# Layer 9: where the direct terms of the state sums are made, and in which banks two of them gather

## The diff under test

A function `pe_direct` makes one direct term. Three of them (second half's quarter 0, first half's quarters 0 and 1) are made after the last transposes in front of the scans and ahead of the inflow of item 0, each behind the `gated` signal that frees its bank. Three more (second half's quarter 1, first half's quarters 2 and 3) follow between the inflows of items 0 and 1. In the second half quarters 0 and 1 gather in banks 6 and 7 in place of banks 0 and 1 (`sum_bank`), and `dve_gated_out` reads them there. Quarters 2 and 3 of the second half keep their direct term in the loop, behind the reading of the first half's sum. The wait for `gated` 4 moves ahead of the inflow of item 0. The number of matmuls is the same.

```diff
--- before.py
+++ after.py
@@ -4208,16 +4208,22 @@
                     t = tp(e, banks[4 + i % 2][:, tok(b)], self.dBT[:, q % 2, b, tok(c)])
                 t.then_inc(T.xin.sem, 1)
 
+            def sum_bank(self, n, c):
+
+                return banks[6 + c] if n and c < 2 else banks[c]
+
+            def pe_direct(self, e, n, c):
+                e.wait_ge(*self.T.diagonal.at(1))
+                e.mm(self.sum_bank(n, c), self.D[:, c, :], self.u[n][:, c, :], True, False)
+
             def pe_sum(self, e, i):
                 T = self.T
                 n, (nn, c) = i // 64, divmod(i % 64, 4)
-                if nn == 0:
-                    e.wait_ge(*T.diagonal.at(1))
-                    if n:
-                        e.wait_ge(*T.gatedout.at(c + 1))
-                    e.mm(banks[c], self.D[:, c, :], self.u[n][:, c, :], True, False)
+                if n and nn == 0 and c >= 2:
+                    e.wait_ge(*T.gatedout.at(c + 1))
+                    self.pe_direct(e, n, c)
                 e.wait_ge(*T.seen.at(i + 1))
-                e.mm(banks[c], ident, self.H[i % 4], False, nn == 15).then_inc(T.summedup.sem, 1)
+                e.mm(self.sum_bank(n, c), ident, self.H[i % 4], False, nn == 15).then_inc(T.summedup.sem, 1)
 
             def pe_gate(self, e, m, k):
                 T, n = self.T, m // 4
@@ -4282,10 +4288,19 @@
                 for c in range(4):
                     e.wait_ge(*T.ducopied.at(c + 1))
                     self.pe_turn_fed(e, 4 + c, banks[2 + c])
+                e.wait_ge(*T.gated.at(1))
+                self.pe_direct(e, 1, 0)
+                e.wait_ge(*T.gated.at(2))
+                self.pe_direct(e, 0, 0)
+                e.wait_ge(*T.gated.at(3))
+                self.pe_direct(e, 0, 1)
+                e.wait_ge(*T.gated.at(4))
                 e.wait_ge(*T.ducopied.at(7))
                 self.pe_inflow(e, 0)
+                self.pe_direct(e, 1, 1)
+                self.pe_direct(e, 0, 2)
+                self.pe_direct(e, 0, 3)
                 e.wait_ge(*T.ducopied.at(8))
-                e.wait_ge(*T.gated.at(4))
                 for i in range(130):
                     if i + 1 < 128:
                         self.pe_inflow(e, i + 1)
@@ -4342,7 +4357,7 @@
                 T = self.T
                 e.wait_ge(*T.summedup.at(64 * n + 61 + c))
                 e.wait_ge(*T.gated.at(4 * n + c + 1))
-                e.tt(self.g[n][:, c, :], banks[c], self.g[n][:, c, :], ALU.mult).then_inc(T.gatedout.sem, 1)
+                e.tt(self.g[n][:, c, :], self.sum_bank(n, c), self.g[n][:, c, :], ALU.mult).then_inc(T.gatedout.sem, 1)
 
             def dve_out(self, e, b):
                 e.wait_ge(*self.T.wout.at(b + 1))
```

## The program it belongs to

```python
hidden, gate = split(x @ in_proj_w)              # 512 and 512 channels
u  = silu(causal_conv4(hidden) + conv_b)
dt, B, C = split(u @ x_proj_w, [128, 16, 16])    # each is RMS-normalised
dt = softplus(dt @ dt_proj_w + dt_proj_b)
s_t = exp(dt_t * A) * s_(t-1) + dt_t * u_t * B_t # 512 channels x 16 states
y_t = sum over the 16 states of s_t * C_t
y   = (y + u * D_param) * silu(gate)             # u * D_param: the direct term
x   = layernorm(x + y @ out_proj_w)
```

## Where the time went without the edit

| | |
|---|---|
| median of 3 runs | 1818.9 us (1818.53 to 1822.46) |
| the profiled execution's own time | 1828.98 us |
| its span in the profile | 1827.2 us |
| mean granted TensorE clock, share of full speed | 0.944 |
| TensorE busy with matmuls (PE) | 1644.9 us, 90% |
| VectorE busy (DVE) | 1163.4 us, 64% |
| ScalarE busy (ACT) | 927.0 us, 51% |
| GpSimd busy (POOL) | 686.1 us, 38% |
| the 128 scans of layer 9 | begin at 1520.5 (first) to 1693.1 (last) |

### Profiler output for the unedited kernel

The page is one execution under the profiler, slowest core; times in us unless marked ns, Lnnn a source line. Parts: engine busy times, 40 slices in busy tenths (PEclk is TensorE's granted clock), DMA queues, the critical chain, the costliest instruction groups (busy, mean ns, idle before and its releaser), DMA issues. The chain is left out here.

```text
span 1827.2 us, 29616 instructions
## 1 busy us (share of the span) xinstructions
PE 1644.9 (90%) x9892; PEld 1216.7 (67%) x9908; DVE 1163.4 (64%) x3187; ACT 927.0 (51%) x2344; POOL 686.1 (38%) x870
## 2 busy tenths in 40 slices
PE   7998999899999989866999789887899898999997
PEld 6886677678888864435888546664567554555686
DVE  4455667657777774655555464883455557999866
ACT  3212778445555557742433106641344289999342
POOL 1113212223333341333333244456333225999412
PEclk9999989999999998987999999978999998999999
DMA  6002610275490005015333440002433501111021
GB/s 244 30 30 70 123 29 2 99 243 185 157 295 1 1 23 255 28 42 172 112 112 94 151 163 1 1 22 84 144 101 100 200 19 47 52 47 47 1 71 47
DMA packets 52536, 166.52 MB, mean 91 GB/s; under 512 B 8473, under 2 KB 29721, under 8 KB 48002
## 3 DMA queue, kind: packets, MB, share of 16 engines
q1 hardware_dynamic: 39570, 131.80, 21.5%
q0 software_dynamic: 10080, 24.69, 4.2%
q10 hardware_dynamic: 2736, 8.13, 1.5%
HBM read 135.62 MB, written 64.79 MB: 110 GB/s over the span
## 5 line engine op out<-in xcount | busy, mean ns | idle before, releaser
L201 PE MATMUL ps<-R 128*128 128x512 f32 (+4 forms) x1824 | 321.1, 342 | 19.9 <-ACT AR L1601 9.7
L204 ACT ACTIVATE AR<-AR 128x128 f32<-128x128 f32 (+3 forms) x547 | 267.0, 557 | 132.3 <-DVE AR L218 94.1
L201 PEld LDWEIGHTS ps<-R 128*128 128x128 f32 (+1 forms) x1824 | 256.7, 194 | 70.4 <-issue 14.7
L326 PEld LDWEIGHTS ps<-cf,AR 128*128 128x128 f32 (+1 forms) x1134 | 140.7, 144 | 127.3 <-issue 60.0
L326 PE MATMUL ps<-cf,AR 128*128 128x128 f32 (+1 forms) x1134 | 200.1, 286 | 20.1 <-DVE AR L207 7.0
L201 PE MATMUL ps<-AR 64*128 64x128 f32 (+6 forms) x1374 | 210.3, 323 | 8.4 <-DVE AR L207 4.8
L201 PE MATMUL ps<-W,AR 128*128 128x256 f32 (+3 forms) x1184 | 197.4, 344 | 7.9 <-ACT AR L1619 7.9
L201 PEld LDWEIGHTS ps<-AR 128*128 128x128 f32 (+2 forms) x1374 | 156.8, 188 | 37.5 <-issue 24.0
L201 PEld LDWEIGHTS ps<-W,AR 128*128 128x128 f32 (+2 forms) x1184 | 150.1, 160 | 36.2 <-issue 17.6
L221 DVE TENSOR_TENSOR_SCAN AR<-AR,ps 128x512 f32<-128x512 f32 x128 | 155.6, 1220 | 21.2 <-PE ps L326 7.4
L207 POOL TENSOR_TENSOR AR<-AR,CR 128x512 f32<-128x512 f32 x128 | 162.9, 1277 | 15.7 <-DVE AR L221 13.6
(11 more groups left out here) (283 smaller groups left out, 3007.7 us busy)
## 6 DMA issues: line engine op xcount, KB each, us to landing
xs<-in_zero SPq DMA_DIRECT2D x33, 1060.0 KB, 33.0
Y<-xs SPq DMA_DIRECT2D x110, 132.5 KB
W<-in_wts SPq DMA_DIRECT2D x4, 2048.0 KB, 8.1
CR<-shd SPq DMA_DIRECT2D x32, 256.0 KB, 3.1
W<-in_wts SPq DMA_DIRECT2D x5, 1280.0 KB, 7.4
WL<-in_gl SPq DMA_DIRECT2D x3, 2048.0 KB, 12.2
AR<-in_gs SPq DMA_DIRECT2D x1, 6144.0 KB, 31.5
W<-zs SPq DMA_DIRECT2D x12, 512.0 KB, 6.9
```

The source lines that it names most:

```text
L201: return self.e.matmul(o, l, r, start=start, stop=stop, skip_group_check=True)
L204: return self.e.activation(o, i, f, bias=bias, scale=scale)
L326: return e.e.transpose(o, i, ident[0:n, 0:n])
```

## Forecast, written ahead of the run

The prediction took TensorE to set the pace of the scans. Gains of 2.0 us at their start and 1.4 us at the change of halves sum to 3.4 us, giving 1815.5 us, between 1812.5 and 1819.0 us.

## Timing with the edit

New time over old: 0.9971, so close to no change.

| | before | after |
|---|---|---|
| median of 20 runs | 1818.72 us (1811.41 to 1832.35) | 1813.87 us (1808.07 to 1820.91) |
| ratio after to before | | 0.9971, 95% interval 0.9958 to 0.9984 |
| the profiled execution's own time | 1828.98 us | 1814.33 us |
| its span in the profile | 1827.2 us | 1812.5 us |

The ratio means about 5.3 us less, between 2.9 and 7.6 us. The two spans differ by 14.7 us, but most of that lies in front of the change: the last four transposes ahead of the scans start at 1515.71 before and at 1505.69 after, with the same instructions up to there. So the traces are compared from those transposes on.

The account below looks back on a forecast made before the run.

Parts of the forecast that it names:

- The pace is TensorE's, 0.86 us for a direct term: In the scans TensorE's sums follow each other at 1.29 us, and each direct term costs 0.86 us of the path.
- About 2 us gained at the start: At the first eight items, only plain items follow the second scan, leaving about 2 us gained if the clock rises earlier.
- the delay of the second scan: At the start of the scans, six early terms and two inflows end near 1525, making the second scan about 3 us late.
- The clock comes up earlier: Ahead of the scans, denser TensorE work was to raise its clock earlier than before, a condition of the 2 us gain.
- About 2.0 us remain at the change of halves, since the two delays mostly overlap: Two terms (1.7 us) and VectorE's delay (four times 0.42 us) mostly overlap: 2.0 us remain of 3.4, 1.4 us gained.
- The six terms as one bundle: Ahead of the second scan, six terms were to run together from 1516.8 with hardly a pause, two or three slowly.
- The slower way: the clock stays low through all six terms: Second scan held back 7 us where 4.3 us are saved, about 1.3 us net lost: 1820.2 us; chance of slower 0.06.
- Passed on whole to the later layers: Behind the scans, the whole 3.4 us gained was to reach the program's end, giving 1815.5 us.

## Review

### Why the prediction was right, and which of its terms were off

The forecast was 1815.5 us, from 1812.5 to 1819.0, by 2.0 us gained at the start of the scans and 1.4 us at the change of halves. Measured were 1813.87 us against 1818.72 us, a ratio of 0.9971 (0.9958 to 0.9984). The main cause is the one it named: once the scans run, TensorE's transposes and sums follow each other without a gap, 1.30 us for an item, and the first half's four direct terms left that stretch for one in which TensorE had stood idle for 1.2 and 1.8 us. Traced from the last transposes in front of the scans to the last scan, the stage shrank from 176.8 to 177.4 us (three traces) to 173.6 and 173.7 us (two). With those four terms alone moved it took 174.1 us, 3.3 of the 3.8 us gained against the first trace, and with all six made early but all eight made again in the loop it took 179.5 us, longer than before. Behind the stage the unchanged layers add 0.1 to 0.9 us, so to the end of the program the traces gained 3.9 and 4.7 us. The time of the whole program does not rank the parts: with the second half's two terms alone moved its ratio was 0.9971 and 0.9974, as low as with all six.

That the forecast sum of 3.4 us came near the stage's 3.8 us is in part luck, as one of its terms was 0.75 us too small and the other 0.3 us too large.

- *The pace is TensorE's, 0.86 us for a direct term.* Held. The kernel with all six terms made early and all eight made again in the loop shows it: its second scan started 9.69 us after the last transposes where the change's started 8.30 us after them, and less those 1.4 us of slower clock its stage comes to 178.1 us, 4.5 us over the change's 173.6 us (3.4 us for four terms and 1.1 us). GpSimd is close behind, with 1.28 us of work for an item, and in the second half the chain that ended last runs over it at the same 1.30 us an item.
- *About 2 us gained at the start.* Too small; by the start of item 4 it was 2.75 us. Of the steps inside, the delay of the second scan was forecast at about 3 us and was 2.3 us (8.3 against 6.0 us after the transposes), since only one early term ran wholly at the lower level, 1.71 us, and the next two took 1.99 us together.
- *The clock comes up earlier.* Held, and small. The granted level was 1.2 GHz at the first direct term, 1.71 us, and 2.4 GHz by the last three, 0.86 us each; it rose about 3 us after the last transposes with the change and 9.4 to 10.7 us after them in three traces of before, where TensorE kept stopping for scans. Two early matmuls that nothing used, otherwise the kernel before, brought 0.5 us of stage. The forecast read the lower level off 1.92 us against 0.86 us, figures of two different views; in the view that shows 1.92 us a term at the upper level shows 1.02 us, so the reading stands. The Trainium skill's page "TensorE: Matmul & The Clock Gate", section "What's actually happening", says that the throttled state is the default and that activity releases it; as to the release the traces agree, with the rise at 3 to 6 us where early terms kept TensorE busy and at 9.4 to 10.7 us where it kept stopping.
- *About 2.0 us remain at the change of halves, since the two delays mostly overlap.* Too small; 2.4 us remained, so 1.0 to 1.1 us were gained and not 1.4 us. Scans that share VectorE with the read-outs held TensorE up by 0.28 and 0.32 us ahead of the two terms that stay, and the transposes behind these came 0.91 and 0.86 us late. So 0.6 us of VectorE's delay stood beside the cost of the two terms, where the forecast left 0.3 us.
- *The six terms as one bundle.* The forecast did not price the parts apart, and they pull against each other. Beside the other four, the second half's pair saved about 1.0 us at the change of halves and cost 0.54 us at the start, where its two terms stand ahead of the second scan: leaving the pair out made the stage only 0.5 us longer. Moved without the four it delayed nothing (the second scan started 6.0 us after the transposes, as before), and the stage was 1.8 us shorter than in the first trace of before.
- *The slower way: the clock stays low through all six terms.* It did not happen in two traces of the change. In the kernel with all six made early and all eight made again in the loop the clock rose about 3 us later than with the change, and the scans started 1.4 us later for it.
- *Passed on whole to the later layers.* Held, and some was added that was not forecast. From the last transposes to the end three traces of before took 311.4 to 311.5 us and two of the change 306.8 and 307.6 us, 3.9 and 4.7 us less for 3.8 us of stage. The added 0.1 and 0.9 us cannot be put down to the clock: behind the stage TensorE has a stretch at the lower level, and in both traces of the change it lay from about 35 to 48 us after the last scan, as in two of the three of before. The two traces differ in one read of a scratch tensor from DRAM for which VectorE waits: 3.97 us from its issue to VectorE's start in the one that ended sooner, 4.67 us in the other. Other kernels gained more behind the stage. With two early matmuls that nothing used the stretch lay from about 32 to 42 us, that read took 3.90 us, and the program ended 2.5 us earlier for only 0.5 us of stage. What moves the stretch was not isolated, and in the remaining trace of before it lay from about 30 to 51 us with no edit at all. The measured 2.9 to 7.6 us hold the traced gains.

### What to carry to other kernels

When the engine that sets the pace starts its loop late, work of the loop whose inputs are ready belongs in front of it, but each piece there delays the first items: four terms earned 3.3 us, two more 0.5 us, though the two alone earned 1.8 us. Price a loop's engine by the distance between starts, and put each moved piece where the trace shows that engine waiting. When runs spread by 20 us and an edit is worth 4, compare the traces from a common instruction on: here a stage repeated to 0.1 us in three kernels, and to 0.6 us in the kernel before.

### What the runs showed of the hardware that was not expected

- Eleven executions of programs that share every instruction up to the scans reached that point between 1499.80 and 1515.71 us, while the stage behind it repeated to 0.1 us in three kernels traced twice and to 0.6 us in one traced three times.
- Behind the stage, where every instruction is the same, the clock fell at different places: the lower level lay from about 35 to 48 us after the last scan in two traces of before, from about 30 to 51 us in one more of them, from about 30 to 44 us in two with the second half's pair alone moved, and from about 32 to 42 us with two unused matmuls added in front of the scans. From the last scan to the end the two traces with the pair took 132.6 us each, the one with the unused matmuls 132.3 us, and three of before 134.0 to 134.7 us.
- One read of a scratch tensor from DRAM in that part of the program took 3.97 us to VectorE's start in one trace of the change and 4.67 us in the other, and the two differ by 0.7 us behind the stage.
- The same six early terms met two rises of the clock: about 3 us after the last transposes in two traces, about 6 us in a third with only the loop behind it changed. That moved the first two scans by 1.4 us.
